# Loading the two x tiles through two DMA queues, two weightings on GpSimd, Wo centred by two engines, and new instruction orders

## The diff under test

1. OWN's x is issued by SP (SyncE) ahead of the weight chunks; OTHER's x becomes the first issue of ScalarE's queue, the router's weights the second.
2. The weighting of units 0 and 1 moves from VectorE to GpSimd, into the stream of WL steps (CW 0, CW 1 behind WL 2 1).
3. VectorE only sums Wo; ScalarE scales the sums and adds them to Wo in two activations.
4. The step lists of TensorE, ScalarE, VectorE and GpSimd are ordered anew. ScalarE rounds chunk (1, 0) before chunk (0, 0); the filler matmuls are dealt out anew (41 before, 43 after); in the last layer TR 12 stands ahead of GU 16 1, and DN 12 and TR 13 ahead of GU 17 1.

```diff
@@ the step lists (parts)
-    FL 0, XT 0, XT 1, FL 1, RL 0, GU 0 0, GU 0 1, R2a 0, GU 1 0, R2b 0 0, R2b 0 1, GU 1 1, GU 2 0, GU 2 1, GU 3 0, FL 2, GU 3
+    FL 0, XT 0, XT 1, FL 1, RL 0, GU 0 0, GU 0 1, R2a 0, GU 1 0, R2b 0 0, R2b 0 1, GU 1 1, GU 2 0, FL 2, GU 2 1, GU 3 0, FL 3,
...
-    1, OW 1, FL 11, RL 1, GU 12 0, GU 12 1, GU 13 0, R2a 1, GU 13 1, R2b 1 0, GU 14 0, GU 14 1, GU 15 0, GU 15 1, GU 16 0, GU
-    16 1, TR 12, GU 17 0, GU 17 1, TR 13, DN 12, TR 14, DN 13, TR 15, DN 14, TR 16, DN 15, TR 17, DN 16, DN 17""")
+    XO 0, OW 0, AT 1, FL 14, OW 1, XO 1, FL 15, RL 1, GU 12 0, GU 12 1, R2a 1, GU 13 0, R2b 1 0, GU 13 1, GU 14 0, GU 14 1, GU
+    15 0, GU 15 1, GU 16 0, TR 12, GU 16 1, GU 17 0, DN 12, TR 13, GU 17 1, TR 14, DN 13, TR 15, DN 14, TR 16, DN 15, TR 17,
+    DN 16, DN 17""")
 ACT_STEPS = steps("""
-    XF 0, XH 0, XF 1, XH 1, W 0 0, RL 0, W 0 1, GU 0 0, W 1 0, GU 0 1, R2a 0, W 1 1, W 2 0, GU 1 0, W 2 1, GU 1 1, W 0 2, GU 2
+    XF 0, XH 0, XF 1, XH 1, RL 0, GU 0 0, W 1 0, GU 0 1, R2a 0, W 1 1, W 2 0, W 0 0, GU 1 0, GU 1 1, W 2 1, GU 2 0, W 0 1, W 1
...
-    16, TR 17, XA 2""")
+    MU 15 1, UC 16 0, MU 16 0, TR 12, UC 16 1, MU 16 1, UC 17 0, MU 17 0, TR 13, UC 17 1, MU 17 1, TR 14, TR 15, TR 16, TR 17,
+    XA 2""")
 POOL_STEPS = steps("""
-    PADS 0, LNp 0, LNp 1, ATC 0, CONST 0, WL 1 0, WL 1 1, WL 2 0, WL 2 1, WL 3 0, WL 0 2, WL 3 1, WL 4 1, WL 4 0, WL 1 2, WL 5
-    0, WL 5 1, WL 2 2, WL 3 2, WL 4 2, WL 5 2, WL 0 0, WL 0 1, XB 0, LNp 2, LNp 3, CS 0, CS 1, CM 0, CM 1, LNp 4, CW 12, CW
-    13, CW 14""")
+    PADS 0, LNp 0, LNp 1, ATC 0, CONST 0, WL 1 0, WL 1 1, WL 2 0, WL 2 1, CW 0, CW 1, WL 3 1, WL 3 0, WL 0 2, WL 1 2, WL 4 0,
+    WL 4 1, WL 2 2, WL 5 0, WL 5 1, WL 3 2, WL 0 1, WL 4 2, WL 5 2, WL 0 0, XB 0, LNp 2, LNp 3, CS 0, CS 1, CM 0, CM 1, LNp 4,
+    CW 12, CW 13, CW 14""")
@@
-WEIGHED = {"D": [0, 1], "P": [12, 13, 14]}
+WEIGHED = {"D": [], "P": [0, 1, 12, 13, 14]}
-FILLS = [6, 1, 10, 2, 1, 6, 3, 4, 4, 1, 1, 2]
+FILLS = [6, 1, 3, 8, 1, 3, 1, 5, 1, 4, 1, 1, 1, 1, 2, 4]
@@
         def _(sp):
+            sp.dma_start(x[:, OWN, :], x_in[OWN]).then_inc(x_loaded[OWN], 16)
             for n in range(CHUNKS):
@@
-            act.dma_start(x[:, OWN, :], x_in[OWN]).then_inc(x_loaded[OWN], 16)
             act.dma_start(x[:, OTHER, :], x_in[OTHER]).then_inc(x_loaded[OTHER], 16)
@@ scalar
+                elif name == "WOC":
+                    act.wait_ge(wo_summed, 1)
+                    copy(wo_mean[:], wo_sum[:], scale=-1.0 / C).then_inc(wo_mean_ready, 1)
+                    act.wait_ge(wo_mean_ready, 1)
+                    for k in range(KC):
+                        ins = nc.scalar.activation(woc[:, k, :], wo_sb[:, k, :], ACT.Identity, bias=wo_mean[:, k:k + 1])
+                    ins.then_inc(woc_ready, 1)
@@ vector
-                    link(V.tensor_reduce(wo_sum[:], wo_sb[:], AX, ALU.add))
-                    V.scalar_tensor_tensor(woc[:], wo_sum[:, :, None].to_broadcast([P, KC, C]), -1.0 / C, wo_sb[:], ALU.mult, ALU.add).then_inc(woc_ready, 1)
+                    V.tensor_reduce(wo_sum[:], wo_sb[:], AX, ALU.add).then_inc(wo_summed, 1)
```

More of the change, by code:

```diff
@@ L58 @@
 PE_STEPS = steps("""
-    FL 0, XT 0, XT 1, FL 1, RL 0, GU 0 0, GU 0 1, R2a 0, GU 1 0, R2b 0 0, R2b 0 1, GU 1 1, GU 2 0, GU 2 1, GU 3 0, FL 2, GU 3
-    1, GU 4 0, GU 4 1, GU 5 0, TR 0, GU 5 1, GU 6 0, DN 0, TR 1, GU 6 1, TR 2, DN 1, GU 7 0, TR 3, GU 7 1, DN 2, TR 4, DN 3,
-    GU 8 0, TR 5, GU 8 1, GU 9 0, DN 4, TR 6, DN 5, GU 9 1, TR 7, DN 6, GU 10 0, TR 8, DN 7, GU 10 1, DN 8, GU 11 0, TR 9, GU
-    11 1, TR 10, DN 9, XT 2, FL 3, QV 0, TR 11, DN 10, KT 0, DN 11, QT 0, QT 1, FL 4, SC 0 0, SC 0 1, FL 5, XT 3, PT 0 0, SC 0
@@ L63 @@
-    2, KT 1, FL 6, PT 0 1, SC 0 3, PV 0 0, SC 1 0, SC 1 1, SC 1 2, SC 1 3, PT 0 2, PV 0 1, FL 7, PT 0 3, PV 0 2, FL 8, PT 1 0,
-    PV 0 3, PT 1 1, FL 9, PV 1 0, PT 1 2, PV 1 1, PT 1 3, FL 10, PV 1 2, OA 0, PV 1 3, OA 1, AT 0, XB 0, XO 0, AT 1, OW 0, XO
-    1, OW 1, FL 11, RL 1, GU 12 0, GU 12 1, GU 13 0, R2a 1, GU 13 1, R2b 1 0, GU 14 0, GU 14 1, GU 15 0, GU 15 1, GU 16 0, GU
-    16 1, TR 12, GU 17 0, GU 17 1, TR 13, DN 12, TR 14, DN 13, TR 15, DN 14, TR 16, DN 15, TR 17, DN 16, DN 17""")
-ACT_STEPS = steps("""
-    XF 0, XH 0, XF 1, XH 1, W 0 0, RL 0, W 0 1, GU 0 0, W 1 0, GU 0 1, R2a 0, W 1 1, W 2 0, GU 1 0, W 2 1, GU 1 1, W 0 2, GU 2
[L69 to L74, removed]
@@ L75 @@
-DVE_STEPS = steps("""
[L76 to L84, removed]
-    16, TR 17, XA 2""")
+    FL 0, XT 0, XT 1, FL 1, RL 0, GU 0 0, GU 0 1, R2a 0, GU 1 0, R2b 0 0, R2b 0 1, GU 1 1, GU 2 0, FL 2, GU 2 1, GU 3 0, FL 3,
@@ new lines @@
+    GU 3 1, GU 4 0, TR 0, GU 4 1, GU 5 0, TR 1, GU 5 1, TR 2, GU 6 0, GU 6 1, DN 0, DN 1, DN 2, TR 3, GU 7 0, TR 4, DN 3, GU 7
+    1, TR 5, DN 4, TR 6, DN 5, GU 8 0, TR 7, GU 8 1, GU 9 0, DN 6, TR 8, GU 9 1, GU 10 0, GU 10 1, DN 7, TR 9, GU 11 0, DN 8,
+    TR 10, GU 11 1, DN 9, DN 10, XT 2, TR 11, QV 0, KT 0, DN 11, QT 0, QT 1, FL 4, SC 0 0, SC 0 1, FL 5, XT 3, FL 6, PT 0 0,
+    SC 0 2, KT 1, FL 7, PT 0 1, SC 0 3, PV 0 0, SC 1 1, SC 1 0, SC 1 3, SC 1 2, PT 0 2, PT 0 3, FL 8, PV 0 1, PT 1 0, FL 9, PV
@@ new lines @@
+    0 2, PV 0 3, XB 0, PT 1 2, PT 1 1, FL 10, PV 1 0, FL 11, PV 1 1, OA 0, PT 1 3, FL 12, PV 1 2, AT 0, FL 13, PV 1 3, OA 1,
+    XO 0, OW 0, AT 1, FL 14, OW 1, XO 1, FL 15, RL 1, GU 12 0, GU 12 1, R2a 1, GU 13 0, R2b 1 0, GU 13 1, GU 14 0, GU 14 1, GU
+    15 0, GU 15 1, GU 16 0, TR 12, GU 16 1, GU 17 0, DN 12, TR 13, GU 17 1, TR 14, DN 13, TR 15, DN 14, TR 16, DN 15, TR 17,
+    DN 16, DN 17""")
+ACT_STEPS = steps("""
+    XF 0, XH 0, XF 1, XH 1, RL 0, GU 0 0, W 1 0, GU 0 1, R2a 0, W 1 1, W 2 0, W 0 0, GU 1 0, GU 1 1, W 2 1, GU 2 0, W 0 1, W 1
+    2, GU 2 1, W 3 0, GU 3 0, W 2 2, W 0 2, W 3 1, GU 3 1, W 4 0, GU 4 0, TR 0, W 3 2, GU 4 1, W 4 1, TR 1, GU 5 0, W 5 0, GU
+    5 1, W 4 2, GU 6 0, W 5 1, GU 6 1, W 5 2, TR 2, TR 3, WOC 0, GU 7 0, TR 4, GU 7 1, TR 5, TR 6, GU 8 0, TR 7, GU 8 1, GU 9
+    0, TR 8, GU 9 1, GU 10 0, GU 10 1, TR 9, GU 11 0, TR 10, GU 11 1, XF 2, TR 11, QV 0, KT 0, QT 0, QT 1, SC 0 0, XF 3, SC 0
+    1, PT 0 0, SC 0 2, KT 1, PT 0 1, SC 0 3, PT 0 2, SC 1 0, SC 1 1, PT 0 3, SC 1 2, CM 0, CM 1, PT 1 0, SC 1 3, PT 1 2, AT 0,
+    AT 1, XH 4, XF 4, RL 1, GU 12 0, GU 12 1, R2a 1, GU 13 0, GU 13 1, GU 14 0, GU 14 1, GU 15 0, GU 15 1, GU 16 0, TR 12, GU
+    16 1, GU 17 0, TR 13, GU 17 1, TR 14, TR 15, TR 16, TR 17""")
@@ new lines @@
+DVE_STEPS = steps("""
+    LNa 0, LNa 1, LNb 0, LNb 1, XL 0, XL 1, RL 0, R1a 0, R1b 0, R1d 0, R1e 0, R1f 0, MU 0 0, MU 0 1, R2b 0 0, R2b 0 1, R2x 0
+    0, R2x 0 1, R2c 0, MU 1 0, MU 1 1, R2d 0, R2e 0, R2f 0, R2g 0, UC 2 1, UC 2 0, UC 3 0, MU 2 0, MU 2 1, MU 3 0, UC 3 1, MU
+    3 1, UC 4 0, MU 4 0, TR 0, UC 4 1, MU 4 1, TR 1, UC 5 0, MU 5 0, UC 5 1, MU 5 1, UC 6 0, MU 6 0, UC 6 1, MU 6 1, TR 2, WOC
+    0, TR 3, UC 7 0, MU 7 0, TR 4, UC 7 1, MU 7 1, TR 5, TR 6, UC 8 0, MU 8 0, TR 7, UC 8 1, MU 8 1, UC 9 0, MU 9 0, TR 8, UC
+    9 1, MU 9 1, UC 10 0, MU 10 0, UC 10 1, MU 10 1, TR 9, UC 11 0, MU 11 0, XA 0, LNa 2, TR 10, XC 0, LNb 2, UC 11 1, MU 11
+    1, TR 11, QV 0, KT 0, XA 1, LNa 3, SC 0 0, LNb 3, SC 0 1, SC 0 2, KT 1, SC 0 3, PV 0 0, SC 1 0, SC 1 1, SC 1 2, SC 1 3, PV
+    0 1, PV 0 2, PV 0 3, PT 1 1, NO 0, PT 1 3, NO 1, OWA 0, LNa 4, XL 4, RL 1, R1a 1, R1b 1, R1d 1, R1f 1, MU 12 0, MU 12 1,
+    R1e 1, R2b 1 0, MU 13 0, R2x 1 0, R2c 1, MU 13 1, MU 14 0, R2d 1, R2e 1, MU 14 1, R2f 1, R2g 1, UC 15 0, MU 15 0, UC 15 1,
+    MU 15 1, UC 16 0, MU 16 0, TR 12, UC 16 1, MU 16 1, UC 17 0, MU 17 0, TR 13, UC 17 1, MU 17 1, TR 14, TR 15, TR 16, TR 17,
+    XA 2""")
@@ L157, in macaron @@
         attn, attn_t = sb("attn", [P, C], f32), sb("attn_t", [P, C], f32)
-        wo_sb, woc, wo_sum = sb("wo_sb", [P, KC, C], f32), sb("woc", [P, KC, C], f32), sb("wo_sum", [P, KC], f32)
+        wo_sb, woc, wo_sum, wo_mean = sb("wo_sb", [P, KC, C], f32), sb("woc", [P, KC, C], f32), sb("wo_sum", [P, KC], f32), sb("wo_mean", [P, KC], f32)
         bo_sb = sb("bo_sb", [P, C], f32)
@@ L218, in macaron @@
         own_scaled, pv_done, own_joined, attn_ready = sem("own_scaled"), sem("pv_done"), sem("own_joined"), sem("attn_ready")
+        wo_summed, wo_mean_ready = sem("wo_summed"), sem("wo_mean_ready")
         x_boc_ready, woc_ready, xo_done, attn_out_done, attn_added = sem("x_boc_ready"), sem("woc_ready"), sem("xo_done"), sem("attn_out_done"), sem("attn_added")
```

## The computation

```python
x = x + 0.5 * moe(layernorm(x))
x = x + attn(layernorm(x), Wq, Wk, Wv, Wo, bo)      # 16 heads of 16, one shared K and V head, causal
x = x + 0.5 * moe(layernorm(x))

def moe(x):                                          # 32 experts, hidden 256, d_ff 96
    probs = softmax(x @ gate_weight.T)               # top 8; the last 4 may be moved onto
    ...                                              # one of the first 4 by a similarity table
    combine = sum over the 8 of one_hot(expert) * routing_weight
    for e in experts:                                # all 32 are computed densely
        g, u = split(x @ wgu[e].T)
        y += (silu(g) * u) @ wd[e].T * combine[:, e]
    return y
```

## The kernel as it stood

| | |
|---|---|
| time, three runs | 142.96 us median (142.71 to 145.42) |
| the profiled execution | 142.65 us, span of its slowest core 140.9 us (cores 137.9 to 140.9) |
| busy, share of the span | TensorE 125.6 us (89%), VectorE 77.0 (55%), ScalarE 65.8 (47%), GpSimd 58.8 (42%) |
| granted TensorE clock | 1.0 on five cores, 0.963 to 0.964 on three |
| HBM read | 10.55 MB |

### Profiler output for the unedited kernel

The page is one execution under the profiler, slowest core; times in us unless marked ns, Lnnn a source line. Parts: engine busy times, 40 slices in busy tenths (PEclk is TensorE's granted clock), DMA queues, the critical chain, the costliest instruction groups (busy, mean ns, idle before and its releaser), DMA issues.

```text
span 140.9 us, 2202 instructions; the slowest of 8 cores (137.9 to 140.9 us)
## 1 busy us (share of the span) xinstructions
PE 125.6 (89%) x728; PEld 99.3 (71%) x728; DVE 77.0 (55%) x208; ACT 65.8 (47%) x137; POOL 58.8 (42%) x73
## 2 busy tenths in 40 slices
PE   3406999999999999999999997899999999898992
PEld 1002735747887898999977965687987787687891
DVE  0025645999776674434494572491325779675231
ACT  0304549996798223232132487669511563252310
POOL 7014019999989999999230010001102000800000
PEclk9999999999999999999999999999999999999999
DMA  3999999999300000000000000000000000000001
GB/s 72 236 313 318 312 334 332 354 334 280 123 0 0 0 2 0 5 0 0 0 0 5 0 0 0 2 0 5 0 0 5 0 0 0 0 0 2 5 0 37
DMA packets 3947, 10.83 MB, mean 77 GB/s; under 512 B 864, under 2 KB 1376, under 8 KB 3936
## 3 DMA queue, kind: packets, MB, share of 16 engines
q1 hardware_dynamic: 3312, 10.37, 23.1%
q10 hardware_dynamic: 624, 0.31, 1.1%
HBM read 10.55 MB, written 0.13 MB: 76 GB/s over the span
## 4 chain that ended last, share of the span: by engine, by line
PE 69%; ACT 9%; DVE 9%; DMA 7%; issue 3%; POOL 0%; ACTq 0%; DVEq 0%
PE gu L713 34%; PE dn L713 19%; DMA x<-x_in 7%; PE job L713 6%; PE tr L823 5%; ACT w_hi L375 3%; ACT probs L467 2%; PE job L893 2%; DVE h L640 2%; ACT h L438 1%; DVE gu L626 1%; DVE ht_lo L646 1%; ACT L467 1%; PE tr L713 1%; DVE cw L611 1%
## 5 line engine op out<-in xcount | busy, mean ns | idle before, releaser
L352 POOL TENSOR_TENSOR w_lo<-raw,w_hi 128x512 fp32r<-128x512 f32 x36 | 46.4, 1324 | 6.6 <-ACT w_hi L375 6.6
L713 PE MATMUL gu<-w_hi,xt_hi 128*128 128x512 f32 x64 | 26.6, 416 | 0.8 <-DVE h L640 0.8
L713 PE MATMUL gu<-w_lo,xt_hi 128*128 128x512 f32 x64 | 25.1, 393 | 0.0
L713 PE MATMUL gu<-w_hi,xt_lo 128*128 128x512 f32 x64 | 19.9, 391 | 0.0
L713 PE MATMUL dn<-w_hi,ht_hi 128*128 128x256 f32 x72 | 19.0, 296 | 0.0
L375 ACT ACTIVATE w_hi<-raw 128x1024 fp32r<-128x1024 f32 x18 | 18.9, 1064 | 0.0
L713 PE MATMUL dn<-w_lo,ht_hi 128*128 128x256 f32 x72 | 17.9, 282 | 0.0
L646 DVE TENSOR_TENSOR ht_lo<-tr,ht_hi 128x512 fp32r<-128x512 f32 x18 | 12.4, 689 | 9.9 <-ACT ht_hi L375 9.9
L438 ACT ACTIVATE h<-gu 128x256 f32<-128x256 f32 x22 | 8.5, 387 | 19.2 <-PE gu L713 19.2
L626 DVE TENSOR_TENSOR gu<-gu,cw 128x256 f32<-128x256 f32 x26 | 10.9, 429 | 11.0 <-ACT h L438 10.5
L375 ACT ACTIVATE ht_hi<-tr 128x512 fp32r<-128x512 f32 x18 | 10.8, 599 | 10.4 <-PE tr L823 10.2
(11 more groups left out here) (175 smaller groups left out, 180.2 us busy)
## 6 DMA issues: line engine op xcount, KB each, us to landing
raw<-weights SPq DMA_DIRECT2D x18, 512.0 KB, 15.4
wqvk<-qvk_w SPq DMA_DIRECT2D x1, 400.0 KB, 16.7
x<-x_in ACTq DMA_DIRECT2D x2, 128.0 KB, 8.2
wo_sb<-wo SPq DMA_DIRECT2D x1, 256.0 KB, 17.3
bo_sb<-bo SPq DMA_DIRECT2D x1, 128.0 KB, 17.1
out_x<-x SPq DMA_DIRECT2D x1, 128.0 KB, 1.7
sim_bd<-sim ACTq DMA_DIRECT2D x4, 4.0 KB, 8.4
gate<-gate_t ACTq DMA_DIRECT2D x1, 32.0 KB, 10.2
```

Of the source, the lines that this page charges most:

```text
L352: ins = V.tensor_tensor(w_lo[:, c, cols], raw[:, c, cols], w_hi[:, c, cols].bitcast(f32), ALU.subtract)
L713: return nc.tensor.matmul(out_, lhs, rhs, start=start, stop=stop, **kw)
```

## Measured

New time over old: 0.9678, so faster.

| | before | after |
|---|---|---|
| time | 142.96 us median of 3 runs (142.71 to 157.75 with seven later ones) | 138.14 us median of 10 runs (137.69 to 154.75) |
| ratio of the times | 1 | 0.9678, 95% interval 0.9641 to 0.9716 |
| the profiled execution | 142.65 us, cores 137.9 to 140.9 | 138.05 us, cores 134.6 to 136.3 |
| TensorE, VectorE, ScalarE, GpSimd busy | 125.6, 77.0, 65.8, 58.8 us | 126.4, 74.7, 66.9, 59.7 us |

A forecast was written before the change was run, and what follows sets the result against it. The start waits for the second x; then TensorE, nearly gapless to about 82 us, keeps the shift. 142.96 - 2.65 (load) - 1.1 (last layer) + 0.7 (fillers, attention) = 139.9 us, range 138.2 to 142.2.

The forecast's parts named there:

- the terms of the load: At the start: the second x lands where the first had landed, 10.52 - 7.87 = 2.65 us earlier, and router and cw follow.
- of the attention: Around the attention: two more fillers and the reordered attention may give back some 0.7 us.
- the term of the last layer: Last layer: moving DN 12 and TR 13 ahead of GU 17 1 wins 1.1 us, about half of TensorE's 2.3 us idle.
- The forecast step: At the start: nothing can run until the second x tile is there, taken up by VectorE at 10.52 us.
- TensorE's solid stretch: From cw at 30.5 to about 82 us TensorE is busy nearly without gaps, so a shift is kept rather than absorbed.
- GpSimd's stream would hold: GpSimd's weight stream takes on two weightings, 0.98 us each; later chunks keep their slack over TensorE's use of them.
- its head start: GpSimd's weight stream, started at 20.69 us, begins about 2.6 us earlier; behind the weightings its lead is about 0.7 us.
- The feared case: GpSimd delivers low parts of groups 3 to 5 too late, TensorE stalls between 33 and 60 us: about 143.5 us.
- The Wo change was off the path: The changed summing and scaling of Wo lies off the path; no term in the sum.

## Looking back

### Why the prediction was right in its direction and wrong in its sum

The forecast was 139.9 us (138.2 to 142.2). Measured were 138.14 us, just under the range, and a ratio of 0.9678, which on 142.96 us is 138.4, just inside it. The direction was right, but the terms of the load (4.60 us where 2.65 was forecast) and of the attention (1.30 lost where 0.7 was forecast) were too small, and the term of the last layer rested on a misreading and came out near by luck.

**The main cause is the early landing of x, ahead of the weights.** With the two loads moved and nothing else, the kernel had a ratio of 0.9787 (0.9675 to 0.9899) and its typical core (the median span of those with a granted clock of at least 0.985) 135.5 us, as that of the whole change (135.45); with all but the loads changed, the typical core stayed at 139.7 us, where it was before. The forecast step, that nothing runs before the second x is there, was right: on the slowest core it was taken up at 4.24 us instead of 10.52, the router started 5.48 us earlier, and 4.60 us of that reached the first scores.

**Its size was the step that failed.** The prediction said that the other x, being first in its own queue, would land where the first x had landed: 10.52 - 7.87 = 2.65 us. Measured were 6.28 us at the second x and 5.48 at the router. (The router then waited 0.83 us for its own weights.) The first x had itself been first in its queue, and was still held up: issued at 0.74 us, it was taken up at 7.87. What held it was the weights, whose first chunk was issued at the same moment on the other queue. With that chunk issued 0.43 us later, the router's 32 KB in its place and own x left alone in queue and place, own x was taken up at 3.1 to 4.0 us on every core; with both tiles in one queue ahead of the chunk, both were there by 4.8 us, the kernel took 137.97 us and the ratio was 0.9643. The Trainium skill (DMA: Bandwidth & Descriptors, "Queues, rings and completion order") says that each DMA engine takes turns between the queues with work, packet by packet; and (same page, "Issuing engines are not separate DMA queues") that transfers issued by the sync and scalar engines run on the same 16 DMA engines and interleave. The traces agree that the loads of the two queues hinder one another: at the head of a queue without weights, own x was taken up at 7.87 us, and with a place ahead of the weights in their queue both tiles were there by 4.08 us on the core shown. In what turns the engines serve the two queues, no run here shows.

**The other cores were not looked at.** The 7.87 and 10.52 us were those of one core, core 3. On core 2 of the same execution before:

```profile
5.47 0.43 DVE L512 BATCH_NORM_STATS2 stats<-x 128x6 f32<-128x256 f32 x1 [2.87 <-DMA x<-x_in]
8.10 0.43 DVE L512 BATCH_NORM_STATS2 stats<-x 128x6 f32<-128x256 f32 x1 [1.80 <-DMA x<-x_in]
```

Before, own x was taken up between 5.1 and 7.9 us and the other between 8.0 and 10.5, and the four cores that had own x by 5.5 us spanned 137.9 to 139.3 us, the four others 140.3 to 140.9. After, the second x comes at 4.0 to 4.7 us on all eight, and the spans are 134.6 to 136.3. The metric takes the slowest core, so the change also gained by narrowing that spread: core 2, which had x early before, went from 137.9 to 135.7 us, core 3 from 140.9 to 135.6. Why x came early on some cores before is open.

**That TensorE's solid stretch keeps a shift was nearly right.** 5.48 us at the router became 4.60 at the first scores. On the slowest core of the whole change the stretch between them took 69.44 us instead of 68.56, with TensorE hardly idle in either and no wait of ScalarE for weights; 0.34 us of this lie in the first eight gate-and-up matmuls (6.21 against 5.87 us), and the cause is open.

What the prediction left out is that the weights' loading does not shift along. With the loads alone ScalarE waited for weight chunks on all eight cores (up to 4.0 us); on the slowest of the one traced execution TensorE stood still for 1.85 us, its clock then fell to 0.57 for 3 us, and it took 70.66 us from the router to the first scores where the others took 68.2 to 69.2. With the whole change three cores waited, 2.0 us at most, and TensorE stopped for at most 0.3 us there. So the new orders are worth nothing on a typical core, and by the ratios about 1% in the slowest one (0.9787 against 0.9678), with intervals that overlap. That they are worth something is borne out by two kernels timed in turn on one chip: the loads alone took 138.80 us or more in all four executions, the whole change with both tiles in one queue 138.64 us or less in all four. That it is by the shorter stops is read from one trace of each and not tried by itself, and in the trace of that second kernel too one core took 70.62 us from the router to the scores, at full clock.

**That GpSimd's stream would hold was right, its head start was not.** It was to begin about 2.6 us earlier and began 5.51 us earlier (15.18 instead of 20.69), by the load alone: in both kernels the chunk it waits for is rounded straight behind the first gate function, 0.28 us after that starts. The two weightings took 2.07 us there (0.98 each forecast), it waited 0.27 us for cw and 1.45 us for a rounded chunk behind them, and TensorE has no wait for w_lo in the trace after. The feared case, low parts of the weights that come too late for TensorE, did not come. Its price of about 143.5 us did not add up either: with the load's gain eaten up and the other terms kept, the sum is 142.96 + 0.7 - 1.1 = 142.6.

**The last layer's term came out right for a wrong reason.** The prediction took 2.3 us of idle TensorE between the last gate-and-up product (126.06 us) and a transpose (128.36) out of the chain of waits. But the chain leaves out what an engine does off it. TensorE's own timeline of before has:

```profile
125.89 0.60 PE L823 MATMUL tr<-ident,h 128*128 128x128 f32 x4
...
127.27 0.64 PE L713 MATMUL dn<-w_hi,ht_lo 128*128 128x256 f32 x4
128.36 0.63 PE L823 MATMUL tr<-ident,h 128*128 128x128 f32 x4 [0.45 <-DVE ht_lo L646]
```

A transpose and a whole down product lie in the gap; 0.45 us was idle. The layer still gained 1.30 us (1.1 forecast): the sum that gives cw starts 10.69 us behind the router's product instead of 12.04, with its steps now ahead of some of the gate work in the lists, and TensorE's stop of 0.6 us for a gate-and-up bank is gone. From that sum to the last addition, where the moved transposes lie, both kernels took 19.2 to 19.3 us. How the 1.30 us divides between the two was not tried.

**The attention cost more than forecast.** 1.30 us against 0.7 for it and the fillers. With the old order put back there, the stretch took 24.7 instead of 26.0 us on seven cores of eight, and the kernel 137.71 and 138.01 us: in the first of these the eighth core took 26.0 us at a lower TensorE clock (0.62 and 0.52 from 98 to 102 us), so the time hardly moved. The Wo change was off the path, as said: neither chain has a step of it.

Sum on the slowest core: -4.60 + 1.30 - 1.30 = -4.60 us, which is the change of the last addition, 138.29 to 133.69. The forecast was -2.65 + 0.7 - 1.1 = -3.05.

### What to carry to other kernels

Small loads that everything waits for should be issued ahead of the first bulk transfer on any queue, not merely first on their own; 0.43 us of lead was enough here, where the loads alone gave 2.1% and the whole change 3.2%. Where the time is that of the slowest of eight cores, read the same row on all of them before sizing a term, because a load that lands early on some cores shows what is possible and a typical core is not the metric. And the chain of waits is no record of an engine's idle time: take that from the engine's own timeline.

### What the runs showed of the hardware

A load of 128 KB issued at 0.74 us took 2.7 to 2.9 us to land on the slowest core with the weights issued 0.43 us later, and 7.1 us with the first 512 KB chunk issued in the same moment on the other queue, though the 16 DMA engines moved 280 to 354 GB/s in the slices from 7 to 34 us either way. With the chunk issued in the same moment, the time at which own x was taken up differed by 2.8 us between cores of one execution (5.12 to 7.87 us), and with the chunk later by 0.9 (3.13 to 3.99 us). The router's 32 KB, issued at 1.17 us together with the first chunk, took 6.96 us.

Single cores ran short stretches near the lower of the two clock levels while the rest of the chip did not: 0.57 in 39 to 42 us after a stretch with 1.15 us of TensorE work in 3, and 0.62 and 0.52 in 98 to 102 us after a stretch that counts as fully busy. The second cost 1.3 us (26.00 us for a stretch that took 24.7 on the other cores). A low clock did not always cost as much: before the change three cores ran at 0.50 from 10 to 18 us, and from the router to the first scores they took 68.4 to 69.1 us, the other five 67.7 to 68.8.
